# In a four-layer transformer's last feed-forward stage, VectorE multiplies the gate and up halves out of PSUM between its routing steps, and the first two blocks' shared output products stand ahead of the gates

## The chip, the cores and the metric

The kernel runs on one core of one Trainium2 chip. A core has five engines that run side by side and meet through semaphores: TensorE (PE, matrix products, its weight loads are shown as PEld), VectorE (DVE), ScalarE (ACT), GpSimd (POOL) and SyncE (SP, which here only issues transfers). The metric is the device time of one execution in microseconds, taken as the median of several.

## The reference, cut to what matters

The program is four layers of attention and feed-forward on 2048 tokens of 128 features. The change touches only the last feed-forward, a mixture of 4 routed experts out of 16 whose gates are spread over 4 blocks of the hidden layer, and of two shared blocks:

```python
def _L3_ffn_ref(x, router_w, correction_bias, gate_w, up_w, down_w, shared_gate_w, shared_up_w, shared_down_w):
    E = 16; G = 4; EPG = E // G; K = 4; TOPK_GROUP = 2; PER_GROUP_K = K // TOPK_GROUP
    def _route(xf, router_w, correction_bias):
        logits = xf @ router_w.T
        scores = jax.nn.sigmoid(logits)
        sb = scores + correction_bias
        grp_top = jax.lax.top_k(sb.reshape(S, G, EPG), PER_GROUP_K)[0]
        group_scores = grp_top.sum(axis=-1)
        _, group_idx = jax.lax.top_k(group_scores, TOPK_GROUP)
        ...
        masked = jnp.where(score_mask > 0, sb, -jnp.inf)
        _, topk_idx = jax.lax.top_k(masked, K)
        w = jnp.take_along_axis(scores, topk_idx, axis=1)
        w = w / (w.sum(axis=-1, keepdims=True) + 1e-20)
    shared_out = jax.nn.silu(sg) * su @ shared_down_w.T
    combine = jnp.zeros((S, E), xf.dtype).at[jnp.arange(S)[:, None], topk_idx].add(w)
    g = jnp.einsum('sc,ech->esh', xf, gate_w)
    u = jnp.einsum('sc,ech->esh', xf, up_w)
    h = jax.nn.silu(g) * u
    hw = h * combine.T[:, :, None]
    routed = jnp.einsum('esh,ehc->sc', hw, down_w)
    return (shared_out + routed).reshape(B, T, C)
```

## The kernel before, in words

The last stage is the function `grouped_experts`. Its tokens are in 4 blocks (b) of 512, its hidden layer in 6 slices (f) of 128: slices 0 to 3 hold the 16 routed experts, slices 4 and 5 the shared ones. A piece m = 6b + f, of 24, is one slice for one block: 128 partitions of hidden units by 512 tokens. The order on every engine is the order in which the code is written.

1. **Routing scores.** PE transposes the normed tokens (L1593) and multiplies by the router (L1583, into `ps_r`).
2. **The pieces.** For each m PE makes the gate half in `ps_g` and the up half in `ps_u`, three matmuls each (L182 to L184, a product of split numbers), each with two buffers. ACT takes Silu of `ps_g` into `sg` (L1569) and copies `ps_u` into `up_sb` (L1571, `l3f_up` in the trace). POOL multiplies the two from SBUF into `h` (L1549). PE's up half m waits for the copy of m-2; ACT's Silu m for POOL's product m-2.
3. **Routing steps.** Meanwhile DVE finds groups and experts (L1472 to L1515, most by helpers with lines L1171 for `tensor_tensor`, L1174 for `tensor_scalar`, L1177 for `tensor_reduce`, L1183 for `reciprocal`). Each step waits for the one before, through the class `Steps`. The tiles are 128x256 (16 groups of 128 tokens by 16 experts), 128x64 (groups) and 128x16.
4. **Gates.** When `gate` is ready PE transposes it in four quarters (L1615, alternating between `ps_t` and `ps_r`), ACT rounds a quarter (L1574), DVE takes the remainder (L1519). Then `spread_gate(b, f)` repeats the gates of a slice's experts over its 128 partitions, by two matmuls with 16 rows (L1626, L1627, "a pair" below) into the two buffers of `ps_c`, which is `ps_g` again.
5. **Output.** DVE multiplies `h` of the routed slices by the spread gates (L1528, "hc" below); `down(b)` makes the output for four groups k of 128 tokens, six products of 128x128x128 each (L1638; each product is two MATMUL rows in the trace), with the pair for block b+1 behind each k. DVE adds the output to `x` (L1532), SP stores it.

Of the kernel before, what the change touches and what calls it, by code (L numbers as in the profile page):

```python
# [11 lines left out]
ALU = mybir.AluOpType  # L12
# [3 lines left out]
P = 128  # L16
D = 128
S = 64
NT = 16
H = 16  # L20
DH = D // H
NEG = -1.0e30
# [1387 lines left out]
def grouped_experts(nc, tag, g, w_router, weights, weights_loaded, correction, out, stored):  # L1410
# [8 lines left out]
    with stage(nc) as (stack, sems):  # L1419
# [9 lines left out]
        up_sb = sb(f"{tag}_up", [P, 2, 512])  # L1429
# [17 lines left out]
                 "gate_hi_ready", "gate_lo_ready", "g_ready", "u_ready", "act_ready", "up_ready", "h_ready",  # L1447
# [7 lines left out]
        with nc.Block() as block:  # L1455
# [8 lines left out]
            def _(dve):  # L1464
                r = Routing(nc, dve, s["step"])
                stats_on_vector(dve)
                for t in range(NT):
# [4 lines left out]
                nc.vector.tensor_scalar(work[:], ps_r[:, 0:NT * E].rearrange("p (t e) -> p t e", e=E), -1.0, None,  # L1472
                                        ALU.mult).then_inc(s["exp_in"], 1)
                dve.wait_ge(s["exp_out"], 1)
                r.ts(work[:], work[:], 1.0, None, ALU.add)
                r.reciprocal(sigm[:], work[:])
                r.tt(biased[:], sigm[:], correction.unsqueeze(1).broadcast_to(full), ALU.add)
# [7 lines left out]
                down4 = c("down4").unsqueeze(1)  # L1485

                r.first_of_max(b4, flat(group), f4, flat(group2), down4.broadcast_to(four))
                r.ts(f4, f4, NEG, None, ALU.mult)
                r.tt(r4, f4, b4, ALU.add)
                r.red(flat(group2), r4)  # L1490
                r.tt(group[:], group[:], group2[:], ALU.add)

                d4 = down4.broadcast_to(small)
                r.first_of_max(group[:], M[0][:], keep[:], M[1][:], d4)
                r.ts(group2[:], keep[:], NEG, None, ALU.mult)
                r.tt(group2[:], group2[:], group[:], ALU.add)
                r.first_of_max(group2[:], M[0][:], keep2[:], M[1][:], d4)
                r.tt(keep[:], keep[:], keep2[:], ALU.add)
                r.ts(keep[:], keep[:], -NEG, NEG, ALU.mult, ALU.add)
                r.tt(r4, b4, flat(keep).unsqueeze(2).broadcast_to(four), ALU.add)  # L1500

                down = c("down16").unsqueeze(1).broadcast_to(full)
                for k in range(4):
                    one = gate if k == 0 else first
                    r.first_of_max(rest[:], M[0][:], one[:], M[1][:], down)
                    if k:
                        r.tt(gate[:], gate[:], first[:], ALU.add)
                    if k < 3:
                        r.ts(work[:], one[:], 4.0 * NEG, None, ALU.mult)
                        r.tt(rest[:], rest[:], work[:], ALU.add)  # L1510
                r.tt(gate[:], gate[:], sigm[:], ALU.mult)
                r.red(M[0][:], gate[:], ALU.add)
                r.ts(M[0][:], M[0][:], 1e-20, None, ALU.add)
                r.reciprocal(M[0][:], M[0][:])
                nc.vector.tensor_tensor(gate[:], gate[:], M[0][:].unsqueeze(2).broadcast_to(full), ALU.mult  # L1515
                                        ).then_inc(s["gate_ready"], 1)
# [4 lines left out]
                for b in range(NB + 1):  # L1521
                    if b < NB:
                        for f in range(NR):
                            n = NR * b + f
                            dve.wait_ge(s["c_ready"], n + 1)
                            dve.wait_ge(s["h_ready"], NF * b + f + 1)
                            hb = h[:, NF * b + f, :]
                            nc.vector.tensor_tensor(hb, hb, ps_c[:, n % 2, :], ALU.mult).then_inc(s["hc_ready"], 1)  # L1528
# [7 lines left out]
            def _(pool):  # L1536
# [9 lines left out]
                for m in range(NB * NF):  # L1546
                    pool.wait_ge(s["act_ready"], m + 1)
                    pool.wait_ge(s["up_ready"], m + 1)
                    nc.gpsimd.tensor_tensor(h[:, m, :], sg[:, m % 2, :], up_sb[:, m % 2, :], ALU.mult  # L1549
                                            ).then_inc(s["h_ready"], 1)  # L1550

            @block.scalar
            def _(act):
# [11 lines left out]
                for m in range(NB * NF):  # L1565
# [4 lines left out]
                    act.wait_ge(s["u_ready"], m + 1)  # L1570
                    nc.scalar.copy(up_sb[:, m % 2, :], ps_u[:, m % 2, :]).then_inc(s["up_ready"], 1)  # L1571
# [6 lines left out]
            def _(pe):  # L1578
# [20 lines left out]
                for m in range(NB * NF):  # L1599
# [6 lines left out]
                    if m >= 2:  # L1606
                        pe.wait_ge(s["up_ready"], m - 1)
                    SplitProducts.matmul(nc, ps_u[:, m % 2, :], w(1, f), tokens).then_inc(s["u_ready"], 1)
                pe.wait_ge(s["gate_ready"], 1)
# [20 lines left out]
                def down(b):  # L1630
                    if b >= 2:
                        pe.wait_ge(s["x_ready"], b - 1)
                    pe.wait_ge(s["h_ready"], NF * b + NF)
                    pe.wait_ge(s["hc_ready"], NR * b + NR)
                    for k in range(4):
                        for f in range(NF):
                            lo = 2 * NF * P + f * P
                            mm = nc.tensor.matmul(ps_y[:, b % 2, P * k:P * k + P], h[:, NF * b + f, P * k:P * k + P],  # L1638
                                                  weights[:, lo:lo + P], start=f == 0, stop=f == NF - 1)
# [670 lines left out]
```

## Time and profile before

| | us |
|---|---|
| median of 3 runs | 1056.44 (1050.4 to 1061.95) |
| the profiled execution, its own time | 1067.42 |
| its span, first to last instruction | 1065.7 |
| mean granted TensorE clock | 0.801 of 2.4 GHz |

The stage of the change begins near 932 us of the span; its pieces begin at 949.2 us. The page's busy shares (PE 79%, DVE 53%, ACT 39%, POOL 37%) are means over four layers, so the argument is read from the rows of the last 120 us. Start times are in us from the span's start. Before a row of the timeline ends, square brackets say how long its engine was idle ahead of it and who ended that.

### The profile page before, as it was taken

Reading aid. Unit: us, or ns where it says so; the run is one execution under the profiler, and the core shown is the slowest. Engines: PE = TensorE matmul, PEld = TensorE weight load, DVE = VectorE, ACT = ScalarE, POOL = GpSimd, SP = SyncE. Lnnn points to the kernel's source line nnn. Section 1 sums busy time; section 2 is a strip of 40 time slices with the busy share of each in tenths; the row PEclk is TensorE's granted clock in tenths of the full one; section 3 lists DMA queues with packets and bytes.
Section 4 is the critical chain, followed back from the end, with each engine's and each line's share of the span. In section 5 each row is a group of like instructions: output and inputs, shape, how many; then the busy total and the mean of one; then the engine's idle time right before and its main releaser. Section 6 shows DMA issues by size and latency. Waiting matters only on the chain. (4 is left out here: it accounts for less than half of the span.)

```text
span 1065.7 us, 19688 instructions
## 1 busy us (share of the span) xinstructions
PE 841.4 (79%) x7088; PEld 681.2 (64%) x7088; DVE 568.8 (53%) x1464; ACT 417.6 (39%) x897; POOL 390.6 (37%) x427
## 2 busy tenths in 40 slices
PE   3799649856966159994479999299999889879598
PEld 1577547634755159994366667278888767667376
DVE  4478322237965624441760566765555558769521
ACT  0466412124755134441665443332222257567000
POOL 4685253645515715542020333530000166159000
PEclk9899659977985579997669555589999989969556
DMA  8910121110002122211501121000000000000000
GB/s 343 387 42 3 45 68 50 34 47 2 2 7 75 46 57 59 56 36 37 219 2 33 51 65 51 0 1 1 1 0 0 0 2 3 2 1 1 0 10 30
DMA packets 34440, 49.80 MB, mean 47 GB/s; under 512 B 5657, under 2 KB 25776, under 8 KB 33587
## 3 DMA queue, kind: packets, MB, share of 16 engines
q1 hardware_dynamic: 29090, 39.11, 11.0%
q0 software_dynamic: 4608, 8.23, 2.6%
q8 instruction: 54, 0.88, 0.4%
q10 hardware_dynamic: 656, 1.32, 0.3%
q14 instruction: 32, 0.25, 0.1%
HBM read 33.25 MB, written 15.33 MB: 46 GB/s over the span
## 5 line engine op out<-in xcount | busy, mean ns | idle before, releaser
L1350 ACT ACTIVATE l2f_sg<-l2f_ps_g 128x512 f32<-128x512 f32 x64 | 38.2, 599 | 102.9 <-PE l2f_ps_g L184 102.9
L2091 PEld LDWEIGHTS l2a_ps_k<-l2a_vb,l2a_work 64*64 64x64 f32 x512 | 48.6, 219 | 25.7 <-issue 17.7
L1404 PEld LDWEIGHTS l2f_ps_y<-late_w,l2f_h 128*128 128x128 f32 x512 | 61.9, 191 | 2.4
L752 POOL DMA_INDIRECT l_tokens<-y_rows,l1f_where x40 | 40.4, 1009 | 62.1 <-DVE y_rows L922 54.5
L1404 PE MATMUL l2f_ps_y<-late_w,l2f_h 128*128 128x128 f32 x512 | 62.1, 275 | 0.0
L400 POOL MEMSET l3a_vb<- 128x1152 f32 x4 | 4.5, 1172 | 145.6 <-POOLq L96 145.6
L1301 DVE SCALAR_TENSOR_TENSOR x<-l2f_ps_y,l2f_gate,x 128x128 f32 (+1 forms) x128 | 37.0, 346 | 36.4 <-PE l2f_ps_y L1404 36.4
L1289 DVE TENSOR_TENSOR l2f_h<-l2f_sg,l2f_ps_u 128x512 f32<-128x512 f32 x64 | 43.6, 686 | 21.7 <-PE l2f_ps_u L184 17.6
L1782 POOL TENSOR_TENSOR l2a_work<-l2a_work 128x512 f32<-128x512 f32 x16 | 21.7, 1355 | 85.0 <-DVE l2a_work L1878 42.9
L2091 PE MATMUL l2a_ps_k<-l2a_vb,l2a_work 64*64 64x17 f32 x512 | 50.2, 266 | 2.3 <-POOL l2a_work L1782 2.3
L2207 POOL DMA_INDIRECT pe_rows<-in_rpe,hops x32 | 31.4, 982 | 45.7 <-issue 26.6
L1996 ACT ACTIVATE l2a_work<-l2a_work,l2a_key_gate 128x64 f32<-128x64 f32 x128 | 32.2, 334 | 40.2 <-DVE l2a_work L1868 40.2
L910 DVE TENSOR_TENSOR l1f_work<-l1f_sg,l1f_ps_u 128x384 f32<-128x384 f32 (+1 forms) x64 | 30.5, 486 | 31.3 <-ACT l1f_sg L990 25.5
L1638 PEld LDWEIGHTS l3f_ps_y<-late_w,l3f_h 128*128 128x128 f32 x192 | 38.4, 305 | 11.8 <-issue 11.8
L1638 PE MATMUL l3f_ps_y<-late_w,l3f_h 128*128 128x128 f32 x192 | 42.0, 404 | 3.5 <-DVE l3f_h L1528 3.5
L2033 PE MATMUL l2a_ps_k<-l2a_qz,pe_rows 128*64 128x128 f32 (+1 forms) x320 | 38.4, 420 | 4.9 <-DVE l2a_qz L1714 4.7
L1097 PE MATMUL l1f_ps_y<-l_weights,l1f_work 128*128 128x128 f32 x320 | 38.1, 275 | 0.0
L1097 PEld LDWEIGHTS l1f_ps_y<-l_weights,l1f_work 128*128 128x128 f32 x320 | 37.4, 192 | 0.0
L2033 PEld LDWEIGHTS l2a_ps_k<-l2a_qz,pe_rows 128*64 128x64 f32 x320 | 26.6, 175 | 14.9 <-issue 5.4
L990 ACT ACTIVATE l1f_sg<-l1f_ps_g 128x384 f32<-128x384 f32 (+1 forms) x64 | 27.2, 438 | 20.8 <-PE l1f_ps_g L184 20.2
L1549 POOL TENSOR_TENSOR l3f_h<-l3f_sg,l3f_up 128x512 f32<-128x512 f32 x24 | 32.2, 1357 | 5.1 <-ACT l3f_up L1571 4.5
L752 POOL DMA_INDIRECT l_tokens<-y_rows,l0f_where x24 | 23.2, 968 | 29.3 <-DVE l0f_where L893 17.5
(487 smaller groups left out, 2411.5 us busy)
## 6 DMA issues: line engine op xcount, KB each, us to landing
l_weights<-in_L_experts SPq DMA_DIRECT2D x1, 6144.0 KB, 30.8
l_weights<-in_L_experts SPq DMA_DIRECT2D x1, 4096.0 KB, 12.9
l2a_work<-max_scratch SPq DMA_DIRECT2D x32, 128.0 KB, 3.0
late_w<-in_L_experts SPq DMA_DIRECT2D x1, 3072.0 KB, 12.2
l_slots_in<-pe_rows SPq DMA_DIRECT2D x1, 2580.0 KB, 39.3
l1f_rows<-l_slots_in SPq DMA_DIRECT2D x16, 129.0 KB, 2.2
l_tokens<-pe_rows SPq DMA_DIRECT2D x1, 2048.0 KB, 43.6
l2a_khop<-l_tokens SPq DMA_DIRECT2D x8, 256.0 KB, 4.5
```

What stands on the lines that cost most here:

```text
L752: nc.gpsimd.indirect_dma_start(out=tokens, out_offset=bass.IndirectOffsetOnAxis(ap=where[0:n, ch % 8, a:a + 1], axis=0), in_=y[0:n, ch % 2 ...
L1097: mm = nc.tensor.matmul(ps_y[0:n, ch % 2, P * a:P * a + P], hT[:, ch % 2, f, P * a:P * a + n], w_down(e, f), start=f == 0, stop=f == NF - 1)
L1289: nc.vector.tensor_tensor(h[:, e % 2, f, :], sg[:, f % 2, :], ps_u[:, f % 2, :], ALU.mult).then_inc(s["h_ready"], 1)
L1301: nc.vector.scalar_tensor_tensor(out=xt, in0=y, scalar=gk, in1=xt, op0=ALU.mult, op1=ALU.add).then_inc(s["x_ready"], 1)
L1350: nc.scalar.activation(sg[:, f % 2, :], ps_g[:, f % 2, :], ACT.Silu).then_inc(s["act_ready"], 1)
L1404: mm = nc.tensor.matmul(ps_y[:, e % 2, r], h[:, e % 2, f, r], w_down(e, f), start=f == 0, stop=f == NF - 1)
L1549: nc.gpsimd.tensor_tensor(h[:, m, :], sg[:, m % 2, :], up_sb[:, m % 2, :], ALU.mult).then_inc(s["h_ready"], 1)
L1638: mm = nc.tensor.matmul(ps_y[:, b % 2, P * k:P * k + P], h[:, NF * b + f, P * k:P * k + P], weights[:, lo:lo + P], start=f == 0, stop=f == ...
L1996: e = nc.scalar.activation(dt[:, u, r], dt[:, u, r], ACT.Exp, scale=-1.0, bias=key_gate[:, bass.ds(i, 1), h:h + 1].rearrange("p a h -> p ( ...
L2033: mm = nc.tensor.matmul(ps_k[S * b:S * b + S, n % 2, c0:c0 + NH * count].rearrange("p (t h) -> p t h", h=NH), pe_T[:, 4 * S * j + S * v:4 ...
L2091: mm = nc.tensor.matmul(ps_k[r, k % 2, (C + 1) * h:(C + 1) * (h + 1)], cw[r, k % 2, S * h:S * h + S], vb[r, k % 2, h, :], start=True, stop ...
L2207: nc.gpsimd.indirect_dma_start(out=pe_rows[:, j, :], out_offset=None, in_=a["rpe"], in_offset=bass.IndirectOffsetOnAxis(ap=hops[:, j:j + 1 ...
```

## The change

ACT's copy of the up half and POOL's product go. DVE multiplies `sg` by `ps_u` straight from PSUM (`hidden(m)`), at a fixed place in its row of routing steps, one or two to each two or three steps; hidden(22) and hidden(23) come behind the last gate step. PE's up half m then waits for DVE's product m-2. Where a `tensor_scalar` by a large constant and an addition stood, five times in all, one `scalar_tensor_tensor` (`less`) stands. On PE the two shared slices' products of blocks 0 and 1 stand between the last piece and the transposes of the gates; those of blocks 2 and 3 stand ahead of `down(b)`'s wait for hc. The sum of each output is made in one accumulation over the four k.

```diff
-                for m in range(NB * NF):
-                    pool.wait_ge(s["act_ready"], m + 1)
-                    pool.wait_ge(s["up_ready"], m + 1)
-                    nc.gpsimd.tensor_tensor(h[:, m, :], sg[:, m % 2, :], up_sb[:, m % 2, :], ALU.mult
-                                            ).then_inc(s["h_ready"], 1)
...
-                    act.wait_ge(s["u_ready"], m + 1)
-                    nc.scalar.copy(up_sb[:, m % 2, :], ps_u[:, m % 2, :]).then_inc(s["up_ready"], 1)
...
+                def less(out, taken, by, values):
+                    r.step.then(nc.vector.scalar_tensor_tensor(out=out, in0=taken, scalar=by, in1=values,
+                                                          op0=ALU.mult, op1=ALU.add))
...
+                def hidden(m):
+                    dve.wait_ge(s["act_ready"], m + 1)
+                    dve.wait_ge(s["u_ready"], m + 1)
+                    nc.vector.tensor_tensor(h[:, m, :], sg[:, m % 2, :], ps_u[:, m % 2, :], ALU.mult
+                                            ).then_inc(s["h_ready"], 1)
+                score_in()
+                score_out()
+                best_of_group()
+                hidden(0)
+                mark(b4, flat(group), f4, w4, down4.broadcast_to(four))
+                hidden(1)
+                mark_first(f4, w4, flat(group2))
+                hidden(2)
+                second_of_group()
+                hidden(3)
+                best_group()
+                hidden(4)
+                hidden(5)
+                next_group()
+                hidden(6)
+                hidden(7)
+                keep_groups()
+                hidden(8)
+                for k in range(4):
+                    pick_max(k)
+                    hidden(3 * k + 9)
+                    pick_mark(k)
+                    hidden(3 * k + 10)
+                    pick_first(k)
+                    hidden(3 * k + 11)
+                weigh()
+                hidden(21)
+                set_gate()
+                hidden(22)
+                hidden(23)
...
                     if m >= 2:
-                        pe.wait_ge(s["up_ready"], m - 1)
+                        pe.wait_ge(s["h_ready"], m - 1)
                     SplitProducts.matmul(nc, ps_u[:, m % 2, :], w(1, f), tokens).then_inc(s["u_ready"], 1)
+                def shared(b):
+                    if b >= 2:
+                        pe.wait_ge(s["x_ready"], b - 1)
+                    pe.wait_ge(s["h_ready"], NF * b + NF)
+                    for k in range(4):
+                        product(b, k, NR, k == 0, False)
+                        product(b, k, NR + 1, False, False)
+                shared(0)
+                shared(1)
                 pe.wait_ge(s["gate_ready"], 1)
...
                 def down(b):
                     if b >= 2:
-                        pe.wait_ge(s["x_ready"], b - 1)
-                    pe.wait_ge(s["h_ready"], NF * b + NF)
+                        shared(b)
                     pe.wait_ge(s["hc_ready"], NR * b + NR)
                     for k in range(4):
-                        for f in range(NF):
...
+                        for f in range(NR):
+                            mm = product(b, k, f, False, k == 3 and f == NR - 1)
```

DVE's row where it marks an expert as the first of the best and goes on to the next, in before (k = 1; L1177, L1171, L1174 are the routing helpers):

```order
1020 L1177 TENSOR_REDUCE l3f_max<-l3f_work 128x16
1021 L1171 TENSOR_TENSOR l3f_work<-l3f_work,l3f_max 128x256
1022 L1171 TENSOR_TENSOR l3f_work<-l3f_work,consts 128x256
1023 L1177 TENSOR_REDUCE l3f_max<-l3f_work 128x16
1024 L1171 TENSOR_TENSOR l3f_work<-l3f_work,l3f_max 128x256
1025 L1171 TENSOR_TENSOR l3f_gate<-l3f_gate,l3f_work 128x256
1026 L1174 TENSOR_SCALAR l3f_work<-l3f_work 128x256
1027 L1171 TENSOR_TENSOR l3f_work<-l3f_work 128x256
```

The same place in the changed kernel (L1556 is hidden, L1483 is `less`):

```order
1025 L1177 TENSOR_REDUCE l3f_max<-l3f_work 128x16
1026 L1556 TENSOR_TENSOR l3f_h<-l3f_sg,l3f_ps_u 128x512
1027 L1171 TENSOR_TENSOR l3f_work<-l3f_work,l3f_max 128x256
1028 L1171 TENSOR_TENSOR l3f_work<-l3f_work,consts 128x256
1029 L1556 TENSOR_TENSOR l3f_h<-l3f_sg,l3f_ps_u 128x512
1030 L1177 TENSOR_REDUCE l3f_max<-l3f_work 128x16
1031 L1171 TENSOR_TENSOR l3f_work<-l3f_work,l3f_max 128x256
1032 L1556 TENSOR_TENSOR l3f_h<-l3f_sg,l3f_ps_u 128x512
1033 L1171 TENSOR_TENSOR l3f_gate<-l3f_gate,l3f_work 128x256
1034 L1483 SCALAR_TENSOR_TENSOR l3f_work<-l3f_work 128x256
```

Three products of pieces now stand among the steps for one expert, and the two instructions at the end have become one.

PE's row from the last piece to the first block's output, in before (here a row counts products, so x6 is 12 MATMULs of the trace):

```order
1369 L184 MATMUL l3f_ps_u<-l3f_x_hi,l3f_w_lo 128x512
1370 L1615 MATMUL l3f_ps_t<-consts,l3f_gate 16x128 x4
1371 L1615 MATMUL l3f_ps_r<-consts,l3f_gate 16x128 x4
...
1380 L1626 MATMUL l3f_ps_g<-l3f_gate_hi,l3f_spread 128x512
1381 L1627 MATMUL l3f_ps_g<-l3f_gate_lo,l3f_spread 128x512
1382 L1638 MATMUL l3f_ps_y<-late_w,l3f_h 128x128 x6
```

And in the changed kernel, at the same place:

```order
1369 L184 MATMUL l3f_ps_u<-l3f_x_hi,l3f_w_lo 128x512
1370 L1677 MATMUL l3f_ps_y<-late_w,l3f_h 128x128 x16
1371 L1695 MATMUL l3f_ps_t<-consts,l3f_gate 16x128 x4
1372 L1695 MATMUL l3f_ps_r<-consts,l3f_gate 16x128 x4
...
1381 L1706 MATMUL l3f_ps_g<-l3f_gate_hi,l3f_spread 128x512
1382 L1707 MATMUL l3f_ps_g<-l3f_gate_lo,l3f_spread 128x512
1383 L1677 MATMUL l3f_ps_y<-late_w,l3f_h 128x128 x4
```

Sixteen shared products stand ahead of the transposes, and a group of the first block's output has four products in place of six.

## Rows read from the trace of the kernel before

**Rows 1.** Busy time by engine in three stretches: first steps, the pieces, the bare routing.
```profile
949.44:952.44 3.00, 3.00 (x9) 2.33 (x10) 2.47 (x3) 2.52 (x4) 0.00 (x0) 0.58 0.00 0
952.44:985.90 33.46, 30.99 (x137) 25.33 (x135) 32.20 (x37) 25.99 (x47) 32.20 (x24) 1.00 0.00 1
985.90:995.60 9.70, 0.00 (x0) 0.00 (x0) 8.93 (x23) 0.00 (x0) 0.00 (x1) 0.51 0.00 0
```

**Rows 2.** Waits from 945 to 1000 us: who waited, total, times, longest.
```profile
PE l3f_ps_t L1615 <- DVE l3f_gate L1515: 12.2, 1, 12.2
ACT l3f_sg L1569 <- POOL l3f_h L1549: 5.4, 20, 0.5
```

**Rows 3.** Timeline around the end of POOL's last product.
```profile
983.05 2.85 POOL L1549 TENSOR_TENSOR l3f_h<-l3f_sg,l3f_up 128x512 f32<-128x512 f32 x2
983.41 1.37 DVE L1171 TENSOR_TENSOR l3f_work<-l3f_work,consts 128x256 f32<-128x256 f32 x1
984.82 0.42 DVE L1177 TENSOR_REDUCE l3f_max<-l3f_work 128x16 f32<-128x256 f32 x1
985.27 0.92 DVE L1171 TENSOR_TENSOR l3f_work<-l3f_work,l3f_max 128x256 f32<-128x256 f32 x1
986.22 0.43 DVE L1171 TENSOR_TENSOR l3f_gate<-l3f_gate,l3f_work 128x256 f32<-128x256 f32 x1
```

**Rows 4.** Instructions by line: count, ns min/median/max, first and last start.
```profile
L1171 DVE TENSOR_TENSOR l3f_group<-l3f_group x3: 224/749/1259, 960.6 to 970.7; 128x64 f32<-128x64 f32 x3
...
L1177 DVE TENSOR_REDUCE l3f_max<-l3f_work x7: 420/420/421, 974.9 to 992.4; 128x16 f32<-128x256 f32 x7
L1177 DVE TENSOR_REDUCE l3f_max<-l3f_group x4: 220/220/222, 961.3 to 969.4; 128x16 f32<-128x64 f32 x4
...
L1289 DVE TENSOR_TENSOR l2f_h<-l2f_sg,l2f_ps_u x64: 669/688/690, 700.9 to 841.3; 128x512 f32<-128x512 f32 x64
```

**Rows 5.** DVE's timeline in the third layer, where DVE multiplies the halves from PSUM (L1289).
```profile
703.80 0.17 DVE L1267 TENSOR_TENSOR l2f_max<-l2f_max 128x16 f32<-128x16 f32 x1
703.89 0.68 DVE L1289 TENSOR_TENSOR l2f_h<-l2f_sg,l2f_ps_u 128x512 f32<-128x512 f32 x1
704.49 0.17 DVE L1174 TENSOR_SCALAR l2f_max<-l2f_max 128x16 f32<-128x16 f32 x1
```

**Rows 6.** PE's matmuls of the pieces, at the start and at the end.
```profile
950.66 0.63 PE L182 MATMUL l3f_ps_u<-l3f_x_hi,l3f_w_hi 128*128 128x512 f32 x1
951.09 0.63 PE L183 MATMUL l3f_ps_u<-l3f_x_lo,l3f_w_hi 128*128 128x512 f32 x1
...
982.82 0.39 PE L183 MATMUL l3f_ps_u<-l3f_x_lo,l3f_w_hi 128*128 128x512 f32 x1
983.04 0.39 PE L184 MATMUL l3f_ps_u<-l3f_x_hi,l3f_w_lo 128*128 128x512 f32 x1
```

**Rows 7.** PE's timeline from the gates' transposes to the last output.
```profile
995.64 1.02 PE L1615 MATMUL l3f_ps_t<-consts,l3f_gate 128*16 128x128 f32 x4 [12.21 <-DVE l3f_gate L1515]
...
1004.14 2.90 PE L1638 MATMUL l3f_ps_y<-late_w,l3f_h 128*128 128x128 f32 x12 [0.87 <-DVE l3f_h L1528]
1006.97 0.79 PE L1626 MATMUL l3f_ps_g<-l3f_gate_hi,l3f_spread 16*128 16x512 f32 x1
...
1008.12 2.93 PE L1638 MATMUL l3f_ps_y<-late_w,l3f_h 128*128 128x128 f32 x12
...
1054.96 6.94 PE L1638 MATMUL l3f_ps_y<-late_w,l3f_h 128*128 128x128 f32 x48 [0.87 <-DVE l3f_h L1528]
```

**Rows 8.** Busy time and granted clock (third number from the end) in other stretches.
```profile
702.80:706.20 3.40, 2.06 (x13) 1.49 (x12) 3.04 (x11) 2.16 (x4) 0.00 (x0) 1.00 0.00 0
...
983.40:986.10 2.70, 0.03 (x1) 0.00 (x0) 2.62 (x3) 0.86 (x2) 2.50 (x2) 1.00 0.00 0
986.10:999.70 13.60, 3.53 (x16) 1.68 (x16) 10.09 (x25) 1.73 (x3) 0.00 (x0) 0.50 0.00 0
999.80:1003.20 3.40, 2.46 (x9) 1.24 (x8) 2.96 (x5) 0.58 (x1) 0.00 (x0) 1.00 0.01 2
1003.20:1057.80 54.60, 51.11 (x182) 40.45 (x182) 10.85 (x17) 0.00 (x0) 0.00 (x0) 0.50 0.04 15
1057.80:1062.00 4.20, 4.10 (x37) 3.91 (x35) 0.06 (x1) 0.00 (x0) 0.00 (x0) 1.00 0.01 2
```

**Rows 9.** PE in the third layer: after a wait, and its output products (L1404).
```profile
704.63 0.51 PE L182 MATMUL l2f_ps_u<-l2f_x_hi,l2f_w_hi 128*128 128x512 f32 x1 [1.34 <-DVE l2f_h L1289]
...
714.47 1.95 PE L1404 MATMUL l2f_ps_y<-late_w,l2f_h 128*128 128x128 f32 x16
```

More of the change, by code:

```diff
@@ new lines, in best_of_group, with mark, mark_first @@
+                def best_of_group():
+                    r.tt(biased[:], sigm[:], correction.unsqueeze(1).broadcast_to(full), ALU.add)
+                    r.red(flat(group), b4)
+                def mark(values, best, one, spare, order):
+                    r.tt(one, values, best.unsqueeze(2).broadcast_to(list(values.shape)), ALU.is_equal)
+                    r.tt(spare, one, order, ALU.mult)
+                def mark_first(one, spare, place):
+                    r.red(place, spare)
+                    r.tt(one, spare, place.unsqueeze(2).broadcast_to(list(one.shape)), ALU.is_equal)
@@ new lines, in _, with second_of_group, best_group, next_group @@
+                w4 = by_group(work)
+                def second_of_group():
+                    less(r4, f4, NEG, b4)
+                    r.red(flat(group2), r4)
+                    r.tt(group[:], group[:], group2[:], ALU.add)
+                def best_group():
+                    r.first_of_max(group[:], M[0][:], keep[:], M[1][:], d4)
+                def next_group():
+                    less(group2[:], keep[:], NEG, group[:])
+                    r.first_of_max(group2[:], M[0][:], keep2[:], M[1][:], d4)
@@ new lines, in keep_groups, with pick_max @@
+                def keep_groups():
+                    r.tt(keep[:], keep[:], keep2[:], ALU.add)
+                    r.ts(keep[:], keep[:], -NEG, NEG, ALU.mult, ALU.add)
+                    r.tt(r4, b4, flat(keep).unsqueeze(2).broadcast_to(four), ALU.add)
+                def pick_max(k):
+                    one = gate if k == 0 else first
+                    if k > 1:
+                        r.tt(gate[:], gate[:], first[:], ALU.add)
+                    if k:
+                        less(rest[:], (gate if k == 1 else first)[:], 4.0 * NEG, rest[:])
+                    r.red(M[0][:], rest[:])
@@ new lines, in pick_mark, with pick_first, weigh, set_gate @@
+                def pick_mark(k):
+                    mark(rest[:], M[0][:], (gate if k == 0 else first)[:], work[:], down)
+                def pick_first(k):
+                    mark_first((gate if k == 0 else first)[:], work[:], M[1][:])
+                def weigh():
+                    r.tt(gate[:], gate[:], first[:], ALU.add)
+                    r.tt(gate[:], gate[:], sigm[:], ALU.mult)
+                    r.red(M[0][:], gate[:], ALU.add)
+                def set_gate():
+                    r.ts(M[0][:], M[0][:], 1e-20, None, ALU.add)
+                    r.reciprocal(M[0][:], M[0][:])
+                    nc.vector.tensor_tensor(gate[:], gate[:], M[0][:].unsqueeze(2).broadcast_to(full), ALU.mult
+                                            ).then_inc(s["gate_ready"], 1)
```

50 lines of the change are left out of this document (13 added, 37 removed).

## The prediction

> **What bounds the kernel now.** I read the waits of the last stage first, then busy time by stretch, then single rows. Three stretches follow one another. In the first, to 983 us, PE, ACT and POOL make the pieces: PE has 33.46 us for them and is busy 30.99, POOL 32.20 [rows 1], and a piece takes 6 matmuls 0.227 us apart, 1.36 us [rows 6]. In the second, PE has nothing left: it waits 12.2 us for DVE's `gate` [rows 2], and DVE alone works from 985.9 to 995.6 [rows 1]. So DVE's routing, from 949.44 to 995.60, 46.2 us, sets when the gates begin. In the third PE is the bound again, at half clock (0.50 from 1003.2 to 1057.8) [rows 8]: blocks of output with short waits of 0.87 us for hc ahead of each [rows 7].
>
> The second thing to see is why routing takes so long. While POOL multiplies, DVE's 128x256 step takes 0.92 to 1.37 us; the first after POOL is done takes 0.43, and in the last of the slow ones ACT and PE are already idle, so POOL is the only company left. The reductions, with one tile read, take 0.42 either way [rows 3, 4]. A 128x64 step takes 0.224 at its shortest and 1.259 at its longest [rows 4]. The Trainium skill (SBUF — State Buffer, Who interferes with whom) says the same: a Vector instruction with two SBUF inputs shares a read interface with a GpSimd instruction that reads SBUF, a reduction does not, and neither does one with only one SBUF input. By that page the new products, which read one half from PSUM, wait for nobody; no row of this stage shows one. It bears on the chance of the fourth rival, not on the sum.
>
> **DVE with the change.** What is left of routing, at the duration of an undisturbed step plus the 0.02 to 0.03 between two: 26 steps on 128x256 (the four of the five new `less` among them, taken like a `tensor_tensor`) by 0.455, 11.8 us; 12 reductions of 128x256 by 0.445, 5.3; 10 steps and 4 reductions on 128x64 by 0.25, 3.5 [rows 3, 4]; the two last on 128x16, 0.5 (the shortest step in [rows 5] takes 0.17); and the first part, 949.44 to 952.44, which POOL never disturbed and which stays at 3.0 [rows 1]. That is 24.2 us. `less` is not in the trace with such tiles; it could cost 0.43 or, if it were twice as slow, 0.9, which adds 2 us to the range.
>
> Into this come 22 products ahead of the gate. In the third layer such a product takes 0.688 us [rows 4], and the next step starts 0.60 us after its start [rows 5]; I take 0.69 each, with the waits ahead of it, 15.2 us. `gate` is ready at 949.44 + 24.2 + 15.2 = 988.9, 6.7 us earlier. With 0.60 a product it is 8.7 earlier, with 0.75 and the slow `less` 3.5. The Trainium skill (VectorE: DVE Perf Modes, The DRAIN you can't avoid) has a next instruction wait until the pipe is empty; [rows 5] show the next start 0.08 us before the end. By the page the price is 0.69, by the row 0.60; the sum holds the larger.
>
> **Who waits for DVE now.** PE's up half m waits for hidden(m-2), and the gate half m+1 is queued behind it; ACT's Silu waits as before. DVE needs 1.65 us a piece (39.4 over 24), PE 1.36, so PE idles about a sixth of the stretch and DVE rarely: after hidden(m-2) three matmuls (0.68) and their pipe (some 0.2) bring u(m), and between hidden(m-2) and hidden(m) lie two steps, a product and two more steps. The places with two products in a row (4 and 5, 6 and 7) come behind five or six small steps, 1.25 us or more. ACT's 24 copies and POOL's 24 products go; both engines have room, their price is the cover that they were: nothing.
>
> **PE up to the output.** The last piece's up half follows hidden(21), about 0.9 us ahead of `gate`, and ends 0.1 ahead of it. Then come the 16 shared products, 32 MATMULs. At full clock 16 take 1.95 us in the third layer, so 0.112 each, 3.6 us in all [rows 9]; at half clock 0.236 (12 in 2.83, 1004.14 to 1006.97) [rows 7], 7.6 us. PE stood idle here, now it is late: the transposes start at 988.9 + 3.5 = 992.4 in place of 995.64, 3.2 us earlier. From there to the first output was 8.5 us, a chain of PE, ACT and DVE [rows 7]. PE comes to it at full clock, where before it came at half; two of the four sets of transposes on the chain take half, 1.0 us less.
>
> **PE in the output.** Blocks 0 and 1 lose 32 MATMULs at 0.236, 7.55 us, since the clock falls ahead of them, as it did at 1003 behind the pairs and their waits [rows 8]. Block 1 keeps its wait of 0.87 for hc; ahead of blocks 2 and 3 it lies under eight shared products (3.8 us cold), which take 1.74 off. Together: 3.2 + 1.0 + 7.55 + 1.74 = 13.5 us.
>
> **The clock of the last two blocks.** From 1003.2 to 1057.8 the clock was 0.50 although PE was never idle but for the short waits: twelve times it ran 12 MATMULs (2.83 us) and then a pair with 16 rows (1.15 us). In the last block, which has no pairs, it rose after 2.8 us [rows 7, 8]. With the change, shared(2) and the first group of down(2) make 24 such MATMULs in one go, 5.66 us, twice that. So I take the rise inside them, some 4.5 us in. Blocks 2 and 3 from there: all at half clock they are 3.8 + 4 x (1.89 + 1.15) + 11.3 = 27.3 us; 4.5 of it at half and 22.8 at 0.112/0.236 = 0.47 is 15.2. As in before (rise inside the last block) they are 15.9 + 7.0 = 22.9. It takes off 7.7 us more if the clock holds through the pairs of down(2); PE was 2.06 busy of 3.40 us at 1.00 in the third layer without a fall [rows 8].
>
> **Sum.** 13.5 + 7.7 = 21.2 us. Against the profiled execution's own 1067.42 this is 1046.2; it lies 11 us above the median shown, outside the stage as far as I see, so from the median 1056.44: 1035.2 us.
>
> **Rivals.**
> 1. *The clock does not rise in block 2, or falls again in its pairs.* The terms above it stay: 13.5 us, 1042.9; in part, 15 to 18. For it: eight of the twelve rows of a group remain full height against a pair, less than before. Chance 0.27.
> 2. *The clock stays high from the pieces on.* Then blocks 0 and 1 (24.3 us) take 11.4 and the last two 12.8: 13.5 + 12.9 + 10.1 = 36.5, 1019.9. Against it: the chain of 8.5 us, in which only 16 transposes are full height, and the fall at 1003. Chance 0.05.
> 3. *DVE and PE go in turns.* If each hidden waits 0.3 us for its up half, 6.6 us are gone, and the gate is ready when it was: 6.9 us in all, 1049.5, or 1041.8 with the clock of block 2. In [rows 5] the products among steps follow without a wait. Chance 0.10.
> 4. *The steps are slow for another reason than POOL.* Then 26 steps at about 1.15 and 10 small at 1.0 add 26 us to the gate: 12.5 slower, 5 with the risen clock: 1061 to 1069. Against it [rows 3], where only POOL ran. Chance 0.02.
> 5. *Slower: PE falls to half clock in the pieces.* Its waits for DVE are new. PE fell after 983.4 when it had nothing [rows 8]. Once at half, a piece takes 6 x 0.427 = 2.56 us [rows 6], more than DVE's 1.65, and PE becomes the bound: 24 pieces 61.5 us, to 1010.7; the shared products 7.6; transposes at 1018.3, 22.7 late; less 7.55 and 1.74 gives 13.4 slower, 1069.8, or 5.7 slower, 1062.1, if block 2 rises. It decides from the point where PE's idle sixth becomes more like a half. PE is then busy without pause, though, which is how it rose near 952 [rows 1], so it would rise again. The Trainium skill (TensorE: Matmul & The Clock Gate, HAM oscillation — how this bites in real kernels) describes kernels whose bursts and waits throw them back to the slow clock each time; in the third layer a wait of 1.34 us for DVE's product did not [rows 8, 9]. Chance 0.06.
>
> **How the numbers follow.** The forecast has 0.50. The three runs of before lie 11.5 us apart, so I allow 4 us of measurement on either side. The range from 1028 to 1047 holds the forecast with its bounds (hidden at 0.60: 1033; slow `less`: 1038.5), rival 1 and the better half of rival 3; it leaves out 0.05 below and some 0.13 above. Faster by more than 1% (under 1045.9), which is about what a measurement can tell from no change: forecast, rivals 1 and 2 and part of 3, 0.86. Within 1%: 0.08. Slower: 0.06.
>
> **What the profile would show.** Right: every DVE step on 128x256 between 950 and 989 at 0.43 us, L1556 at 0.69 with idle time ahead near nothing, `gate` ready 39.5 us after the first step, PE's transposes 3.5 us behind it, granted clock 1.00 through the pieces from 955 on, 12.1 us for down(0) and for down(1), no idle ahead of down(2) and down(3), and a clock of 1.00 from within 6 us of shared(2) on. Wrong: steps of 0.9 and more without POOL; PE waits on L1556 that add to more than 10 us; a clock of 0.50 in the pieces; or a clock that is high already in down(0).

## The result, and the profile after

The changed kernel takes 1048.07 us in the median of 20 runs (1045.16 to 1054.36); the kernel before, in 20 runs, 1061.25 us (1048.77 to 1068.59). The medians are 13.2 us apart, a ratio of 0.988. The measured ratio, which is 0.9925 with a 95% interval of 0.9898 to 0.9951, leaves out executions more than 1.5% above the fastest of their kernel, and here that takes out a real part of before's: those in which the clock rose late, as shown below. The change is a gain either way, and a smaller one than the 21.2 us forecast. The forecast time was 1035.2 us, in a range of 1028 to 1047 that the median misses by 1 us.

The profiled execution took 1045.58 us (span 1043.8), against 1067.42 and 1065.7 before, 21.8 us less. I call the time from the first routing step (DVE, the row on `ps_r`) to the start of the last addition to `x` the stretch. It was 112.5 us before; it is 1040.07 - 949.25 = 90.8 now. Nearly all of the 21.8 us, 21.7, are in it.

The first rows are DVE's timeline at the end of the routing, for the slow and fast steps of [rows 3].

```profile
984.00 0.88 DVE L1171 TENSOR_TENSOR l3f_gate<-l3f_gate,l3f_work 128x256 f32<-128x256 f32 x2
984.91 0.42 DVE L1177 TENSOR_REDUCE l3f_max<-l3f_gate 128x16 f32<-128x256 f32 x1
985.37 0.69 DVE L1556 TENSOR_TENSOR l3f_h<-l3f_sg,l3f_ps_u 128x512 f32<-128x512 f32 x1
985.97 0.17 DVE L1174 TENSOR_SCALAR l3f_max<-l3f_max 128x16 f32<-128x16 f32 x1
986.17 0.25 DVE L1183 RECIPROCAL l3f_max<-l3f_max 128x16 f32<-128x16 f32 x1
986.46 0.42 DVE L1550 TENSOR_TENSOR l3f_gate<-l3f_gate,l3f_max 128x256 f32<-128x256 f32 x1
```

A step follows 0.60 us after the start of the product ahead of it, as in [rows 5]. `gate` is ready at 986.88, 37.6 us after the first step in place of 46.2. The view of the new line by itself, and of `less`, answers [rows 4]:

```profile
L1556 DVE TENSOR_TENSOR l3f_h<-l3f_sg,l3f_ps_u x24: 680/686/690, 953.2 to 987.4; 128x512 f32<-128x512 f32 x24
...
  ACT l3f_sg L1636: 5.8, 5
  PEld l3f_ps_u L182: 5.2, 12
  PE l3f_ps_u L182: 1.0, 4
...
L1483 DVE SCALAR_TENSOR_TENSOR l3f_work<-l3f_work x3: 418/425/427, 956.8 to 979.5; 128x256 f32<-128x256 f32 x3
```

The indented rows are who waited for the products. DVE had no idle time ahead of one; PE's matmuls waited 1.0 us in all, their weight loads 5.2 (most of the loads' waits held no matmul up). The next rows are PE's, for [rows 7].

```profile
986.91 3.73 PE L1677 MATMUL l3f_ps_y<-late_w,l3f_h 128*128 128x128 f32 x32
990.48 0.60 PE L1695 MATMUL l3f_ps_t<-consts,l3f_gate 128*16 128x128 f32 x4
...
998.15 2.08 PE L1677 MATMUL l3f_ps_y<-late_w,l3f_h 128*128 128x128 f32 x8 [0.78 <-DVE l3f_h L1600]
...
1014.76 2.08 PE L1677 MATMUL l3f_ps_y<-late_w,l3f_h 128*128 128x128 f32 x8
...
1017.92 2.08 PE L1677 MATMUL l3f_ps_y<-late_w,l3f_h 128*128 128x128 f32 x8
...
1024.22 4.35 PE L1677 MATMUL l3f_ps_y<-late_w,l3f_h 128*128 128x128 f32 x24
1028.50 0.49 PE L1706 MATMUL l3f_ps_g<-l3f_gate_hi,l3f_spread 16*128 16x512 f32 x1
1028.84 0.39 PE L1707 MATMUL l3f_ps_g<-l3f_gate_lo,l3f_spread 16*128 16x512 f32 x1
...
1034.40 5.62 PE L1677 MATMUL l3f_ps_y<-late_w,l3f_h 128*128 128x128 f32 x48
```

The 32 shared MATMULs delay the transposes; a group with its pair takes 3.16 us where it took 4.00; and the 24 in a row at 1024.22 end at full clock. The granted clock in the stretches between its changes (third number from the end; 0.50 is the half clock, 1.2 GHz, 1.00 the full one, 2.4 GHz), for [rows 8]:

```profile
953.50:996.50 43.00, 39.98 (x187) 29.51 (x187) 36.61 (x83) 15.38 (x26) 0.00 (x0) 1.00 0.00 1
996.50:1027.00 30.50, 28.94 (x95) 21.16 (x95) 8.04 (x12) 0.00 (x0) 0.00 (x0) 0.50 0.04 15
1027.00:1040.00 13.00, 13.00 (x93) 10.89 (x92) 3.35 (x5) 0.00 (x0) 0.00 (x0) 0.99 0.07 27
```

It rose 31 us earlier than in before's profile (1057.8).

### The profile page after: what moved, and what is told of

It is laid out like the page before. It is cut to its first block and busy times, and to the rows that moved or that the text cites. A ratio compares the mean times of both kernels' runs of the same rounds, so it can differ in the third digit from the quotient of the medians.

```text
span 1043.8 us, 19657 instructions
## 1 busy us (share of the span) xinstructions
PE 830.9 (80%) x7088; PEld 669.8 (64%) x7088; DVE 561.3 (54%) x1483; ACT 405.1 (39%) x873; POOL 358.4 (34%) x403
## 5 line engine op out<-in xcount | busy, mean ns | idle before, releaser
L1404 PEld LDWEIGHTS l2f_ps_y<-late_w,l2f_h 128*128 128x128 f32 x512 | 61.9, 191 | 2.4
L1404 PE MATMUL l2f_ps_y<-late_w,l2f_h 128*128 128x128 f32 x512 | 62.1, 275 | 0.0
L1289 DVE TENSOR_TENSOR l2f_h<-l2f_sg,l2f_ps_u 128x512 f32<-128x512 f32 x64 | 43.6, 686 | 21.7 <-PE l2f_ps_u L184 17.7
L1859 POOL TENSOR_TENSOR l2a_work<-l2a_work 128x512 f32<-128x512 f32 x16 | 21.7, 1357 | 84.4 <-ACT l2a_work L2073 48.6
L1677 PEld LDWEIGHTS l3f_ps_y<-late_w,l3f_h 128*128 128x128 f32 x192 | 30.5, 247 | 9.1 <-issue 6.0
L1677 PE MATMUL l3f_ps_y<-late_w,l3f_h 128*128 128x128 f32 x192 | 33.8, 343 | 1.6 <-DVE l3f_h L1600 1.6
L975 ACT ACTIVATE l1f_x_hi<-l1f_ps_t,expert_col 128x384 fp32r<-128x384 f32 (+1 forms) x16 | 9.9, 619 | 61.1 <-PE l1f_ps_t L1057 61.1
## 6 DMA issues: line engine op xcount, KB each, us to landing
l_slots_in<-pe_rows SPq DMA_DIRECT2D x1, 2580.0 KB, 39.5
```

What stands on the lines that cost most here:

```text
L1289: nc.vector.tensor_tensor(h[:, e % 2, f, :], sg[:, f % 2, :], ps_u[:, f % 2, :], ALU.mult).then_inc(s["h_ready"], 1)
L1404: mm = nc.tensor.matmul(ps_y[:, e % 2, r], h[:, e % 2, f, r], w_down(e, f), start=f == 0, stop=f == NF - 1)
L1677: return nc.tensor.matmul(ps_y[:, b % 2, P * k:P * k + P], h[:, NF * b + f, P * k:P * k + P], weights[:, lo:lo + P], start=start, stop=stop)
```

## The experiments

The profile moved as forecast and the medians moved less, so the first question was what the executions of before differ by. Each time below is split into the stretch and the rest, the execution's own time less the stretch.

**1. The kernel before, four more profiles (look1 to look4), without an edit.**

> The kernel before, unchanged, profiled once more. Its 20 runs span 1048.77 to 1068.59 us, and the profile on which the prediction rests was one of the slowest (1067.42). Theory A (the last stage holds the spread): a faster execution shows the granted clock risen to 1.00 earlier than in the last output block, that is in block 1 or 2, and the stretch from the first routing step (DVE, L1472) to the last addition (L1532) shorter than the 112.5 us of the first profile by as much as the whole time is. Theory B (another layer holds it): that stretch stays within 2 us of 112.5 whatever the time, and the difference lies ahead of 949 us.

> The kernel before, unchanged, another profile; as for the look before it. Theory A: time minus 1067.4 equals the stretch minus 112.5 within 3 us. Theory B: the stretch is 112.5 within 2 us.

> The kernel before, unchanged, another profile; as for the two looks before it. Theory A: time minus 1067.4 equals the stretch minus 112.5 within 3 us. Theory B: the stretch is 112.5 within 2 us.

> The kernel before, unchanged, a fourth profile. Theory A: time minus 1067.4 equals the stretch minus 112.5 within 3 us. Theory B: the stretch is 112.5 within 2 us.

| | time | stretch | rest | clock rose in the output at |
|---|---|---|---|---|
| first profile | 1067.42 | 112.50 | 954.9 | 1057.8 (block 3) |
| look1 | 1062.52 | 105.32 | 957.2 | 1043 (block 2) |
| look2 | 1067.20 | 112.51 | 954.7 | 1057.5 (block 3) |
| look3 | 1068.78 | 112.50 | 956.3 | 1059 (block 3) |
| look4 | 1062.54 | 105.35 | 957.2 | 1043 (block 2) |

The stretch has two values, 7.2 us apart, and the place of the rise tells which. PE's rows of look1 around it:

```profile
1040.38 2.90 PE L1638 MATMUL l3f_ps_y<-late_w,l3f_h 128*128 128x128 f32 x12 [0.87 <-DVE l3f_h L1528]
1043.21 0.49 PE L1626 MATMUL l3f_ps_g<-l3f_gate_hi,l3f_spread 16*128 16x512 f32 x1
1043.55 0.39 PE L1627 MATMUL l3f_ps_g<-l3f_gate_lo,l3f_spread 16*128 16x512 f32 x1
1043.87 1.61 PE L1638 MATMUL l3f_ps_y<-late_w,l3f_h 128*128 128x128 f32 x12
1045.40 0.49 PE L1626 MATMUL l3f_ps_g<-l3f_gate_hi,l3f_spread 16*128 16x512 f32 x1
```

And the same place of the program in look2:

```profile
1037.73 2.90 PE L1638 MATMUL l3f_ps_y<-late_w,l3f_h 128*128 128x128 f32 x12 [0.87 <-DVE l3f_h L1528]
1040.56 0.79 PE L1626 MATMUL l3f_ps_g<-l3f_gate_hi,l3f_spread 16*128 16x512 f32 x1
1041.15 0.62 PE L1627 MATMUL l3f_ps_g<-l3f_gate_lo,l3f_spread 16*128 16x512 f32 x1
1041.70 2.93 PE L1638 MATMUL l3f_ps_y<-late_w,l3f_h 128*128 128x128 f32 x12
```

The same 12 MATMULs behind the same wait are followed by the rise in one execution and not in the other. Theory A holds: it named the right place, and the time moved with the stretch within its 3 us in all four. It does so only roughly: look1's time is 4.9 below the first, its stretch 7.2, and the rest, elsewhere in the program, differs by 2.3 on its own. Theory B falls. Of the 20 runs of before 8 lie at 1066.8 to 1068.6, where the late rise puts them (954.7 to 956.3 + 112.5), six lie at 1059.7 to 1062, and six from 1048.8 to 1056.4, which were not seen in a profile.

**2. Each half of the change alone.** dve_only keeps DVE's products and PE's old order:

```diff
-                shared(0)
-                shared(1)
...
-                        shared(b)
+                        pe.wait_ge(s["x_ready"], b - 1)
                     pe.wait_ge(s["hc_ready"], NR * b + NR)
                     for k in range(4):
-                        for f in range(NR):
-                            mm = product(b, k, f, False, k == 3 and f == NR - 1)
+                        for f in range(NF):
+                            mm = product(b, k, f, f == 0, f == NF - 1)
```

> The DVE half of the change alone: DVE multiplies the halves from PSUM among its steps, PE's order is that of before (all 24 output products of a block in its down). In two of the four further profiles of before the clock rose at 1043 us in place of 1058 and the last stretch (first routing step to last addition) was 105.3 us in place of 112.5. Theory A (the sum of the prediction holds, and what before's executions differ by is when the clock rises in the output): the gate comes 8.5 us earlier and the transposes follow at once; the output part keeps before's form and its lottery, so the last stretch is 103 us (late rise) or 96 (early rise), the median 9 us under before, 1052, spread as wide as before's. Theory B (the DVE half is hidden by something else): under 3 us faster.

pe_only is the kernel before with `shared` and the new `down` on PE, ACT's copies and POOL's products kept:

```diff
+                shared(0)
+                shared(1)
                 pe.wait_ge(s["gate_ready"], 1)
...
+                    if b >= 2:
+                        shared(b)
```

> The PE half of the change alone: ACT copies and POOL multiplies as before, but the shared products of blocks 0 and 1 stand ahead of the gates' transposes and those of 2 and 3 ahead of the wait for hc. Theory A: the first 32 MATMULs lie in the 12 us in which PE waited for the gate and cost nothing, 7.5 us and 1.7 us of waits go, and the clock rises in the shared products of block 2 in every execution: last stretch 95.5 us, whole time 1050 with a narrow spread. Theory B (no certain rise): last stretch 103 us with late rise, whole time from 1044 to 1060.

| | median us (range, runs) | ratio to before, 95% | stretch in the profile | rise |
|---|---|---|---|---|
| dve_only | 1042.49 (1040.32 to 1046.30, 6) | 0.9819, 0.977 to 0.9868 | 87.0 | 1009.7, end of block 0 |
| pe_only | 1054.59 (1051.43 to 1059.93, 12) | 0.9933, 0.99 to 0.9966 | 99.1 | 1038.5, block 2 |
| the whole change | 1048.07 (1045.16 to 1054.36, 20) | 0.9925, 0.9898 to 0.9951 | 90.8 | 1027, block 2 |

As plain ratios of the medians the three are 0.982, 0.994 and 0.988. The halves were measured apart from the whole, but before's median was 1061.31 beside them and 1061.25 beside it. The DVE half alone is 18.8 us under before's median, twice the 9 that I expected (the stretch of 87.0 lies under both of theory A's, 103 and 96), and 5.6 us faster than the whole change. Its gate comes as early (transposes at 986.52, 37.7 us after the first step at 948.84, and 8.5 us earlier than in before). The rest is the clock; PE's rows of dve_only:

```profile
1006.11 2.93 PE L1677 MATMUL l3f_ps_y<-late_w,l3f_h 128*128 128x128 f32 x12
1008.96 0.79 PE L1704 MATMUL l3f_ps_g<-l3f_gate_hi,l3f_spread 16*128 16x512 f32 x1
1009.56 0.46 PE L1705 MATMUL l3f_ps_g<-l3f_gate_lo,l3f_spread 16*128 16x512 f32 x1
1010.80 1.60 PE L1677 MATMUL l3f_ps_y<-late_w,l3f_h 128*128 128x128 f32 x12 [0.78 <-DVE l3f_h L1600]
```

The second row of the pair took 0.46 where it had taken 0.62: the clock rose there, right behind the last group of block 0, and stayed, through eight further pairs. Of pe_only theory A gave the rise in block 2, which came, and a stretch 3.6 us too short (95.5 against 99.1), a time 4.6 too short (1050 against 1054.59) and a narrow spread, where the runs lie 8.5 us apart, all inside theory B's 1044 to 1060. So one profile with the rise in block 2 does not show that it comes there in every execution. In that profile the gate came 46.9 us after the first step (0.7 later than in before), the chain from its transposes (998.00) to the first output product (1007.16) took 9.2 us, all at half clock, where before's took 8.5, and the 24 MATMULs ran nearly all at half clock (5.49 us, rise 5.3 us in).

**3. The products of blocks 2 and 3 put back (split_tail).** Blocks 0 and 1 keep theirs ahead of the gates.

```diff
-                    if b >= 2:
-                        shared(b)
+                    if b >= 2:
+                        pe.wait_ge(s["x_ready"], b - 1)
...
-                        for f in range(NR):
-                            mm = product(b, k, f, False, k == 3 and f == NR - 1)
+                        for f in range(NR if b < 2 else NF):
+                            first, last = (False, k == 3 and f == NR - 1) if b < 2 else (f == 0, f == NF - 1)
+                            mm = product(b, k, f, first, last)
```

> The changed kernel, but the shared products of blocks 2 and 3 go back among their k, six products to a group, as before; blocks 0 and 1 keep theirs ahead of the gates. No 24 MATMULs at a stretch stand in block 2. Theory A (that stretch is what raises the clock): the rise comes in the last block in some executions and earlier in others, last stretch 100 us (late) or down to 92, median 5 us or more above the changed kernel's 1048, spread wider than its 9 us. Theory B (the place of these products matters only for the two waits of 0.87 us): 1.7 us above the changed kernel, the same spread.

1054.61 us (1052.50 to 1058.61, 12 runs), ratio 0.9918 (0.9885 to 0.995), stretch 98.3: 6.5 us above the whole change where the waits are worth 1.7. The spread is 6 us, not wider; theory A was right on the time and wrong on that. Two stretches of split_tail:

```profile
997.50:1042.00 44.50, 42.06 (x139) 31.23 (x138) 10.13 (x15) 0.00 (x0) 0.00 (x0) 0.50 0.03 12
1042.00:1049.00 7.00, 5.87 (x50) 5.43 (x48) 1.51 (x3) 0.00 (x0) 0.00 (x0) 1.00 0.12 40
```

Beside dve_only this is the plainest pair. The work and the DVE side are the same, and only the shared products of blocks 0 and 1 have moved, from half-clock groups into PE's time ahead of the gates. It takes 32 MATMULs from the half-clock part, and the kernel is 12.1 us slower; in the two profiles the clock then rises some 31 us later (1041.8, and 1009.7 in dve_only, from first steps at 950.47 and 948.84). In groups of 8 with a pair between them, at half clock, it never rose: seven profiles, 51 such groups, none. Of groups of 12 at half clock, 62 in seven profiles, 4 were followed by a rise. At that rate 51 without one would come by luck about one time in thirty (an estimate that takes the groups as independent), so that groups of 8 do worse than groups of 12 is likely and not shown beyond doubt.

**4. POOL kept busy (pool_busy).** 24 more products of POOL, into a tile that nobody reads, in the changed kernel:

```diff
+                for m in range(NB * NF):
+                    pool.wait_ge(s["act_ready"], m + 1)
+                    if m:
+                        pool.wait_ge(s["busy"], m)
+                    nc.gpsimd.tensor_tensor(busy[:], xT[:, 0:512], xT[:, 512:1024], ALU.mult).then_inc(s["busy"], 1)
```

> The changed kernel, with 24 more POOL products of two SBUF tiles (128x512) into a tile that nobody reads, each let go by ACT's Silu; ACT's copies stay away. Theory A (POOL's products are what made DVE's steps slow): while they run, the steps with two SBUF inputs take 0.9 to 1.4 us, reductions stay at 0.42 and the products from PSUM at 0.69, and the gate comes 12 to 25 us later than in the changed kernel (37.6 us after the first step). Theory B (ACT's copies or PE made them slow): all steps stay at 0.42 and the time is that of the changed kernel.

One run, 1060.67 us. `gate` came 49.1 us after the first step, 11.4 later than in the changed kernel, just under my bracket. DVE's timeline of pool_busy:

```profile
956.32 0.42 DVE L1177 TENSOR_REDUCE l3f_group<-l3f_work 128x64 f32<-128x256 f32 x1
956.77 0.69 DVE L1557 TENSOR_TENSOR l3f_h<-l3f_sg,l3f_ps_u 128x512 f32<-128x512 f32 x1
...
971.91 0.22 DVE L1171 TENSOR_TENSOR l3f_group<-l3f_group 128x64 f32<-128x64 f32 x1
972.16 0.20 DVE L1174 TENSOR_SCALAR l3f_group<-l3f_group 128x64 f32<-128x64 f32 x1
972.39 1.40 DVE L1171 TENSOR_TENSOR l3f_work<-l3f_work,l3f_group 128x256 f32<-128x256 f32 x1
973.82 0.69 DVE L1557 TENSOR_TENSOR l3f_h<-l3f_sg,l3f_ps_u 128x512 f32<-128x512 f32 x1
```

And POOL's timeline of the same run:

```profile
969.31 1.28 POOL L1623 TENSOR_TENSOR l3f_busy<-l3f_xT 128x512 f32<-128x512 f32 x1 [0.36 <-ACT l3f_sg L1642]
972.16 1.35 POOL L1623 TENSOR_TENSOR l3f_busy<-l3f_xT 128x512 f32<-128x512 f32 x1 [1.57 <-ACT l3f_sg L1642]
```

In POOL's pause (970.6 to 972.2) the steps take 0.20 to 0.22; the one at 972.39 runs on until just after POOL's product ends at 973.5. Reductions and the products from PSUM are untouched. Theory B falls: POOL makes the slow steps, not ACT's copies, which this kernel has not. That is the rule that the prediction took from the Trainium skill (SBUF — State Buffer, Who interferes with whom), and the trace agrees: 1.40 us with POOL, 0.42 without. The prediction gave the rule too widely: the page says that a Vector instruction with one SBUF input stays clear of GpSimd only outside the two-port modes, which a `tensor_scalar` can enter. In before, steps of that kind with one SBUF input took 1.26 and 1.27 us beside POOL (957.37, 979.24) and 0.29 without (986.68).

**5. Where the shared products should stand.** If long rows of full-height MATMULs (128 rows, against the 16 of a pair) raise the clock, they belong at the start of each block. shared1_late:

```diff
                 shared(0)
-                shared(1)
...
-                    if b >= 2:
+                    if b >= 1:
                         shared(b)
```

> The changed kernel, but only block 0's shared products stand ahead of the gates; block 1's stand ahead of down(1)'s wait for hc, as those of blocks 2 and 3 do. Theory A (24 full-height MATMULs in a row raise the clock, groups of 8 with a pair between never do): the transposes come 1.8 us earlier, block 1 does its 16 MATMULs at half clock (3.8 us) but loses its wait, and the clock rises in block 1 in every execution: last stretch 83 to 85 us against 90.8, time 1041. Theory B (the clock rose at 1027 in the changed kernel for another reason, such as time since the fall): no rise before block 2, 1 us slower than the changed kernel.

shared_each:

```diff
-                shared(0)
-                shared(1)
...
-                    if b >= 2:
-                        shared(b)
+                    shared(b)
```

> The changed kernel with no shared products ahead of the gates: each block's stand ahead of its own down's wait for hc, block 0's too. Theory A: the transposes follow the gate at once, 3.5 us earlier; block 0 opens with 24 full-height MATMULs in a row, so the clock rises in block 0 in every execution and stays: from there 59 us of half-clock work take 30; last stretch 74 to 78 us, time 1031. Theory B: rise not before block 2, last stretch 95 us, time 1052.

fill_gaps:

```diff
-                shared(0)
-                shared(1)
                 pe.wait_ge(s["gate_ready"], 1)
                 for q in range(NB):
+                    if q == 2:
+                        shared(0)
...
                 for f in range(NR):
+                    if f == 2:
+                        shared(1)
                     spread_gate(0, f)
```

> The changed kernel with block 0's shared products between the second and third quarter of the gates' transposes, and block 1's between the first two and the last two pairs of block 0, where PE waits for ACT and DVE; blocks 2 and 3 as in the changed kernel. Theory A: both groups lie in PE's waits of the 7.6 us chain and cost little, and they keep PE at work there; if that holds the clock up through the chain, groups of 8 with a pair between need only not to lose it: last stretch 67 to 72 us, time 1026. If it falls all the same (0.50 in block 0), nothing raises it before block 2: last stretch 87 us, time 1044. Theory B (the order in the chain does not matter to the clock): the second figure in every execution.

| | median us (range, runs) | ratio to before, 95% | stretch | rise |
|---|---|---|---|---|
| shared1_late | 1041.57 (1037.29 to 1045.75, 6) | 0.9812, 0.9768 to 0.9855 | 84.7 | 1019, block 1 |
| shared_each | 1034.33 (1033.88 to 1040.30, 7) | 0.9758, 0.9718 to 0.9799 | 79.4 | 1005.5, block 0 |
| fill_gaps | 1044.36 (1036.55 to 1045.45, 6) | 0.9838, 0.979 to 0.9887 | 89.2 | 1027.5, block 2 |

PE's rows of shared_each, and its two stretches:

```profile
1000.28 5.48 PE L1677 MATMUL l3f_ps_y<-late_w,l3f_h 128*128 128x128 f32 x24
1005.69 0.49 PE L1704 MATMUL l3f_ps_g<-l3f_gate_hi,l3f_spread 16*128 16x512 f32 x1
...
1006.35 1.16 PE L1677 MATMUL l3f_ps_y<-late_w,l3f_h 128*128 128x128 f32 x8
```

```profile
999.00:1005.50 6.50, 6.50 (x28) 5.72 (x26) 1.37 (x2) 0.00 (x0) 0.00 (x0) 0.50 0.00 0
1005.50:1034.00 28.50, 28.50 (x189) 22.60 (x188) 10.05 (x15) 0.00 (x0) 0.00 (x0) 1.00 0.08 29
```

The rise goes where the 24 stand, each time: block 1, block 0. shared_each beats both kernels, by 27 us and by 14 in the medians. Its stretch is 1.4 us longer than my upper bound, since the rise came only at the end of the 24. In fill_gaps the clock was kept at 1.00 to 996.6, then fell in the first products of block 0, and blocks 0 and 1 ran at half clock as in the second figure of its expectation; the rise came at 1027.5, in the pair right behind the 24. One of its six runs took 1036.55, which no profile explains.

The profiled executions of shared_each (1040.30) and shared1_late (1045.75) are the slowest of their kernels, 6.0 and 4.2 us above the medians, and their rests are 961, where all others are 954.5 to 957.4. The excess lies ahead of the stretch (the first step comes at 955.45 in both, at 948.8 to 951.9 elsewhere), in code that all these kernels share, the attention of the fourth layer. The same 17 us of shared_each, and below them of the changed kernel:

```profile
870.00:887.00 17.00, 16.92 (x168) 12.49 (x152) 9.02 (x12) 7.90 (x14) 8.86 (x13) 0.52 0.01 2
870.00:887.00 17.00, 16.85 (x263) 13.18 (x269) 13.88 (x20) 11.03 (x22) 11.95 (x17) 0.89 0.01 3
```

PE is busy in both, at clock 0.52 and 0.89, so the place of a rise differs between executions there too. The stretches in the table are not touched by it.

**6. The changed kernel again (after_look).**

> The changed kernel, unchanged, profiled once more. Its 20 runs span 1045.16 to 1054.36 us. Theory A (the rise in block 2 is certain): rise within 6 us of the start of shared(2), last stretch 90 to 93 us, and what its executions differ by lies ahead of the last stage. Theory B: in a slower execution the rise comes in block 3, last stretch 98 us.

1047.01 us, stretch 90.8, as in the first profile; the rest is 956.2 against 954.8. Seven profiles have 24 MATMULs in a row at half clock: in six the clock rose inside them, in fill_gaps in the pair right behind. What made some of its 20 runs take 1053 was not caught.

## Why the prediction was wrong

**What bounds the kernel**: right. The gate and then PE set the end.

**DVE with the change**: right in kind, 39.5 us to the gate forecast, 37.6 measured. The 22 products cost 0.60 each, as [rows 5] show, not the 0.69 that I took to be safe; 22 x 0.09 = 2.0 us is the whole difference. `less` costs 0.42.

**Who waits**: DVE never did. PE was idle for 1.2 of 34.7 us (952.25 to 986.91) and not for a sixth, and its clock stayed at 1.00 through the pieces. Rivals 3, 4 and 5 did not happen, and pool_busy excludes rival 4 outright.

**PE up to the output**: the transposes came 41.2 us after the first step against 43.0 forecast, and the chain took 7.7 us against 7.5. The 32 shared MATMULs took 3.57, 0.112 each as I had it, though the 1.95/16 that I gave as its source is 0.122.

**PE in the output**: the eight groups lost 8 x (4.00 - 3.16) = 6.7 us, not 7.55. The 0.236 that I took, 2.83/12, holds a cost per group that stays: four MATMULs less saved 0.84, 0.21 each. The waits went as forecast.

**The last two blocks**: the rise came 2.8 us into shared(2), not 4.5; blocks 2 and 3 took 15.9 us (1024.22 to 1040.07) against 15.2. An earlier rise and a longer time go together because I halved everything at full clock: a group of 8 with its pair took 1.75 us there (1029.16 to 1030.91), not 3.04 x 0.47 = 1.44.

**The sum**: 21.2 us forecast, 21.7 measured between these two profiles, and 1046.2 us forecast for a profiled execution that took 1045.58. That this is so close is in part luck: up to the transposes it gained 1.8 us more than forecast, and the chain (0.2), blocks 0 and 1 (0.6) and blocks 2 and 3 with their waits (0.5) less. The step that failed is the last one, where I took the sum off the median: "it lies 11 us above the median shown, outside the stage as far as I see". It lay inside. The profile of before was one with the late rise, and the term "as in before (rise inside the last block)", 22.9 us, is only right for such executions. Against those with a stretch of 105.3, two of five profiles, the change takes off 14.5 us, which is about what the medians of 20 runs show (13.2). Of the 7.7 us of the clock term, 7.2 were there already in such executions. Before's median was also 1061.25 in 20 runs, where the three shown had 1056.44. So of the 12.8 us between forecast and median 8.0 are the gain and 4.8 the base.

Behind this stands a reading that was too strong. I saw 12 groups at half clock in one profile and took it that groups of 12 MATMULs with a pair between them do not raise the clock. In some executions the rise does follow such a group: twice in the five profiles of before, once in dve_only and once in split_tail. So moving the shared products of blocks 0 and 1 ahead of the gates had a price that no term of my sum and no rival held: it left groups of 8, and behind none of these did the clock rise. With the DVE half in place, the PE half costs 5.6 us in the medians.

What stays open: why in dve_only the rise came in block 0, while in before it came in block 2 at the earliest seen, and what the runs of before near 1050 us look like. On PE dve_only and before differ only ahead of block 0 (when the gate comes, and the clock in the chain behind it), and no run takes that apart.

## What to carry to other kernels

Before a sum is taken from one profile, look whether that execution stands for the median: split its time at the stage of the change, and profile the kernel before two or three times more if its runs spread over as much as half the forecast gain (here three runs lay 11.5 us apart, against a forecast gain of 21.2). On PE, work at half clock has two prices, its own and the clock that it may win back; gather full-height matmuls in one long row at the start of such a part, ahead of short ones with few rows, and do not thin it by moving them away. Elementwise work of two SBUF inputs that GpSimd does beside VectorE is paid by VectorE's steps with two SBUF inputs; a VectorE step with one operand from PSUM was not held.

## What the runs showed of the hardware

- The clock rose at the end of the same 12 MATMULs at half clock, behind the same wait of 0.87 us, in look1 and not in look2. It rose inside 24 in a row in six profiles of seven, 2.8 to 5.3 us in, and right behind them in the seventh; behind groups of 12 with pairs of 16 rows between in 4 of 62, and behind such groups of 8 in none of 51.
- PE was busy for 51.11 of 54.60 us at half clock without a rise (before, 1003.2 to 1057.8).
- Once at full clock, PE kept it through groups of 8 or 12 with a pair between (1005.5 to 1034 in shared_each, 1009.7 to 1036 in dve_only), the patterns that seldom or never won it; in fill_gaps it fell in the first such group (995.98).
- A DVE step on 128x256 with two SBUF inputs took 0.42 us alone and up to 1.52 beside POOL's product of two SBUF tiles (pool_busy, 993.86); a `tensor_scalar` with one SBUF input 0.29 and up to 1.27 (before); reductions stayed at 0.42 and products with one operand from PSUM at 0.69.
- Within a row of MATMULs of 128x128x128 in f32, two of which make a product, one more cost 0.21 to 0.22 us at half clock (8 in 2.01, 12 in 2.83, 24 in 5.42) and 0.11 at full (8 in 1.09, 12 in 1.53, 32 in 3.57).
